# Weaving the sums of target ranges between the slot tiles in layers 2 to 4 of a graph network

### What does this kernel compute?

```python
def gated(x):                      # two rounds, layers 0 and 1 of the kernel
    h = relu(x @ proj.T + b)
    for l in range(2):
        trans = einsum('nh,tdh->tnd', h, edge_W[l])
        agg = segment_sum(trans[edge_type, src], dst, 3125)
        h = relu(gru_cell(agg, h, ...))
    return h @ out_w.T + out_b

def relational(x):                 # three rounds, layers 2, 3 and 4 of the kernel
    res = h = x @ res_w + res_b    # h of the first round is x itself
    for W, root, b in ...:
        xw = einsum('nd,rdo->rno', h, W)
        msg = xw[etype, src] / max(counts[etype, dst], 1)
        h = res + relu(segment_sum(msg, dst, 3125) + h @ root + b)
    return h

def gcn(x):                        # layer 5: symmetric degree norm, sum over rows, @ W.T + b
def mlp(x):                        # means of edge attributes by target and by sender, two matmuls
```

### Which lines change?

All engines now walk one common list, `plan(k)`. In layers 2 to 4, the list puts a range's sum one round behind the last tile that it needs: `LIMITS` says how many ranges have all their slots in the tiles of the first 1, 2, 3, 4 and 5 rounds, the sums of a round's ranges are spread over the 25 tiles of the next round, `LAG` = 5 tiles later, and they come three ranges in a row. GpSimd starts to gather a round's ranges when that round is stored, instead of the whole layer. The ranges of the last round are summed after the tiles. Layer 1 keeps its order. A test on the device checks that `LIMITS` holds for the input; otherwise the general path runs, as before for other limits.

With it go these: the `agg_rows` buffer no longer serves to stage attributes, which now lie in weights and buffers that are free; the scatter of attributes is divided anew over the layers (96, 128, 88, 88 and 16 instructions in layers 1 to 4 and after, where it was 0, 168, 104, 104 and 40), some ahead of the gathers and then one per three gathers; the loads of inverse counts, two ahead of a layer's second tile before, are issued at tiles 10 and 18; the degree reductions are divided over layers 2, 3 and 4 (40, 40, 45 tiles, where it was 65 and 60); and the target lanes are made in the layer norm between layers 1 and 2. One more list row is stored and read in the making of the gather indices.

```diff
-AT = {2: range(0, 21), 3: range(21, 34), 4: range(34, 47), 5: range(47, 52)}
+AT = {1: range(0, 12), 2: range(12, 28), 3: range(28, 39), 4: range(39, 50), 5: range(50, 52)}
+AT_FIRST = {1: 32, 2: 80, 3: 40, 4: 40}
+WIDE = G * TC
+LIMITS = (24, 57, 95, 131, NW)
+LAG = 5
...
+        def plan(k):
+
+            at = [(i, 0, "tile", i) for i in range(NQ)]
+            for v in range(NW):
+                turn = next(r for r, limit in enumerate(LIMITS) if v < limit)
+                first = LIMITS[turn - 1] if turn else 0
+                step = TB / (LIMITS[turn] - first)
+                at.append((NQ + v if k == 1 else (turn + 1) * TB + LAG + (v // 3 * 3 + 2 - first) * step, 1, "sums", v))
+            return [(kind, n) for _, _, kind, n in sorted(at)]
...
+                if k == 2:
+                    eng.wait_ge(q("lanes_ready"), 2)
+                    eng.dma_start(targets_d.rearrange("(a r) p -> r a p", a=5), trow_u8[0:NWP * 4 // 5])\
+                       .then_inc(q("lanes_stored"), 16)
+                for kind, i in plan(k):
+                    if kind == "sums":
+                        if k >= 2 and i >= GW and i % GW == 5 and i // GW + 1 < NGRP:
+                            after(eng, "agg_evac", k, 4 * (i // GW))
+                            inv_load(i // GW + 1)
+                        continue
                     after(eng, "x1_evac", k, i + 1)
                     if k == 1:
                         eng.wait_ge(q("code_put"), i + 1)
@@ -485,22 +514,25 @@
                        .then_inc(q(f"x1_stored_{i % XS}"), 16)
                     if i % QS == 0 and i // QS + NS - 1 < TB:
                         lanes_load(k, i // QS + NS - 1)
-                    if k >= 2 and i == 0:
-                        for gi in range(2):
-                            inv_load(gi)
-                    if k == 2 and i == 20 * QS:
-                        eng.wait_ge(q("lanes_ready"), 2)
-                        eng.dma_start(targets_d.rearrange("(a r) p -> r a p", a=5), trow_u8[0:NWP * 4 // 5])\
-                           .then_inc(q("lanes_stored"), 16)
+                    if k >= 2 and i in (10, 18):
+                        inv_load((i - 10) // 8)
                 if k == 1:
                     eng.wait_ge(q("inv_ready"), INV_PIECES)
                     eng.dma_start(inv_d, acc[TYPE_ROWS, 0:NU]).then_inc(q("inv_stored"), 16)
-                else:
-                    for gi in range(2, NGRP):
-                        after(eng, "agg_evac", k, 4 * (gi - 1))
-                        inv_load(gi)
                 after(eng, "acc_evac", k, NGRP)
                 general(k)
+                if k < 4:
+                    attrs_sent(eng, k)
+                if k == 1:
+                    attr_load(attrs_0, AT[2][:6])
+                    eng.wait_ge(q("attr_loaded"), 48)
+                    after(eng, "gru_h", 1, NCH)
+                    attr_load(attrs_1, AT[2][6:])
+                if k == 2:
+                    attr_load(attrs_1, AT[3])
+                if k == 3:
+                    attr_load(attrs_0, AT[5])
+                    attr_load(attrs_1, AT[4])
...
+            for n in range(AT_FIRST[1]):
+                send_attrs(1, n)
             for i in range(NQ):
                 if i >= XS:
                     slot_wait(eng, "x1_stored", XS, 1, NQ, i - XS)
                 eng.tensor_copy(xs[:, i % XS, 4 * P:RECORD_COLS], code[:, 4 * i:4 * i + 4]).then_inc(q("code_put"), 1)
-            eng.wait_ge(q("rows_cleared"), 32)
+                if i % 2 == 0:
+                    send_attrs(1, AT_FIRST[1] + i // 2)
+            send_attrs(1, AT_FIRST[1] + (NQ + 1) // 2)
+            attrs_sent(eng, 1)
             eng.wait_ge(q("idx_ready"), PIECES)
             for k in range(1, 5):
                 if k >= 2:
-                    send_attrs(k, spare)
-                for i in range(NQ - XS, NQ):
-                    slot_wait(eng, "x1_stored", XS, k, NQ, i)
+                    for n in range(AT_FIRST[k]):
+                        send_attrs(k, n)
                 for v in range(NW):
+                    if k == 1 and v == 0:
+                        for i in range(NQ - XS, NQ):
+                            slot_wait(eng, "x1_stored", XS, k, NQ, i)
+                    if k >= 2 and v in (0,) + LIMITS:
+                        done = TB * (((0,) + LIMITS).index(v) + 1)
+                        for i in range(done - XS, done):
+                            slot_wait(eng, "x1_stored", XS, k, NQ, i)
                     if v >= RS:
                         after(eng, "win_mm", k, v - RS + 1)
                     rows_of(rec[:, v % RS, :], x1_d[0:RECS + 1, :], idx[:, v:v + 1], q(f"rec_got_{v % RS}"))
+                    if k >= 2 and v % 3 == 1 and AT_FIRST[k] + v // 3 < G * len(AT[k]):
+                        send_attrs(k, AT_FIRST[k] + v // 3)
                 after(eng, "acc_evac", k, NGRP)
                 eng.wait_ge(q("bad_known"), 1)
                 general(k)
...
+            def sum_window(k, v):
+                i = v // 3
+                if v % 3 == 0 and i >= 2:
+                    after(eng, "agg_evac", k, i - 1)
+                after(eng, "dhot", k, v + 1)
+                slot_wait(eng, "rec_got", RS, k, NW, v)
+                for j in range(4):
+                    last = mm(ps[:, 4 + i % 2, (v % 3) * WT:(v % 3 + 1) * WT], rec[:, v % RS, j * P:(j + 1) * P],
+                              dhot[:, v % DS, j * WT:(j + 1) * WT], start=j == 0, stop=j == 3)
+                last.then_inc(q("win_mm"), 1)
+                if v % GW == 4 and v >= GW:
+                    transform(k, v // GW - 1)
+
+            def layer(k):
+                for kind, n in plan(k):
+                    if kind == "tile":
+                        spread_slots(k, n)
+                    else:
+                        sum_window(k, n)
...
+            eng.wait_ge(q("targets_known"), 1)
+            for a in range(5):
+                last = mm(ps[0:NWP * 4 // 5, 7 if a < 4 else 3, a % 4 * P:(a % 4 + 1) * P],
+                          place[:, a * (NWP * 4 // 5):(a + 1) * (NWP * 4 // 5)], wt("ident"), start=True, stop=True)
+            last.then_inc(q("lanes_mm"), 1)
+            eng.wait_ge(q("lanes_ready"), 2)
...
-                    for gi in range(NGRP):
+                    for kind, n in plan(k):
+                        if kind == "tile":
+                            keep_tile(n)
+                        elif n % GW == 4 and n >= GW:
+                            keep_sums(n // GW - 1)
+                    for gi in range((NW - 5) // GW, NGRP):
...
-                beside = {1: [(20 + 4 * a, list_piece, a) for a in range(PIECES)] + [(69, judge)]
-                             + [(78 + 4 * a, invert_counts, a) for a in range(INV_PIECES)],
-                          2: [(14 * QS, target_lanes), (16 * QS, target_places), (18 * QS, keep_targets)]}.get(k, [])
+                beside = {1: [(20 + 4 * a, invert_counts, a) for a in range(INV_PIECES)] + [(60, judge)]
+                             + [(66 + 4 * a, list_piece, a) for a in range(PIECES)]}.get(k, [])
...
-                    if k == (2 if s_ < 13 else 3):
+                    if k == (2 if s_ < 8 else 3 if s_ < 16 else 4):
...
+                if i == 1:
+                    target_codes()
+                if i == 3:
+                    target_nodes()
+                if i == 5:
+                    target_lanes()
+            keep_targets()
             ln_invert(0)
+            target_places()
```

More of the change, by code:

```diff
@@ L278, in graph_kernel @@
                 sums = three("sums", [P, 2, P + A])
-                amark = three("amark", [P, len(AT[5]) * G * TC])
             with ExitStack() as general_buffers:
@@ L321, in graph_kernel @@
         none_f = spare[:, 3 * 512:3 * 512 + NTILE]
-        pos_all = spare[:, 0:TB * NWP].rearrange("p (s v) -> p s v", v=NWP)
+        pos_all = spare[:, 0:(TB + 1) * NWP].rearrange("p (s v) -> p s v", v=NWP)
+        attrs_0 = w[:, 0:6 * WIDE]
+        attrs_1 = w[:, W_AT["edge1_0"]:W_AT["out"]]
+        attrs_2 = rec[:].rearrange("p a b -> p (a b)")
         org_all = tmp_flat[:, 0:TB * NWP].rearrange("p (s v) -> p s v", v=NWP)
@@ L422, in record_put, with attr_rows @@
             eng.wait_ge(q(f"rec_got_{s}"), 16 * (4 * len(range(s, NW, RS)) + v // XO + 1))
+        def attr_rows(k, n):
+            buf = attrs_0 if k == 5 or k < 3 and n < 6 else attrs_2 if k == 1 else attrs_1
+            n -= 6 if k < 3 and n >= 6 else 0
+            return buf[:, n * WIDE:(n + 1) * WIDE]
+        def plan(k):
[6 more added lines that the diff above has]
+            return [(kind, n) for _, _, kind, n in sorted(at)]
         def attrs_sent(eng, k):
@@ L469, in inv_load, with attr_load @@
                    .then_inc(q(f"inv_loaded_{gi % 2}"), 16)
-            def attr_load(k, buf):
-                g0, n = AT[k][0], len(AT[k])
-                eng.dma_start(buf[:, 0:n * G * TC], mark_d[:, g0 * G * TC:(g0 + n) * G * TC]).then_inc(q("attr_loaded"), 16)
```

(90 more changed lines are left out.)

9 lines of the change are left out of this document (4 added, 5 removed).

### Where does the old version spend its time?

The page is one execution under the profiler, slowest core; times in us unless marked ns, Lnnn a source line. Parts: engine busy times, 40 slices in busy tenths (PEclk is TensorE's granted clock), DMA queues, the critical chain, the costliest instruction groups (busy, mean ns, idle before and its releaser), DMA issues.

```text
span 2797.1 us, 46110 instructions
## 1 busy us (share of the span) xinstructions
PE 2460.6 (88%) x15920; PEld 2184.9 (78%) x15920; DVE 1852.3 (66%) x6119; ACT 853.3 (31%) x1498; POOL 1586.2 (57%) x1706
## 2 busy tenths in 40 slices
PE   7798888877879998887999887999889998887999
PEld 3587777755779994777999877999878997787896
DVE  4887777765768785775776487776446775343784
ACT  2576666643441113342000441001440001344001
POOL 0777777740126665777665674664766665777000
PEclk9899999999999999999999999999999998899999
DMA  8422222214886661688776996776997772577891
GB/s 287 124 64 63 62 62 63 63 31 150 270 261 181 174 175 48 196 259 258 213 234 187 285 286 201 236 233 186 306 291 216 224 224 75 196 255 236 252 265 44
DMA packets 271228, 520.09 MB, mean 186 GB/s; under 512 B 61966, under 2 KB 115520, under 8 KB 270083
## 3 DMA queue, kind: packets, MB, share of 16 engines
q1 hardware_dynamic: 184763, 289.41, 33.8%
q0 software_dynamic: 86224, 227.59, 27.5%
HBM read 323.85 MB, written 192.99 MB: 185 GB/s over the span
## 4 chain that ended last, share of the span: by engine, by line
PE 38%; DMA 20%; POOL 19%; DVE 10%; issue 8%; ACT 3%; SPq 0%; DVEq 0%; POOLq 0%; ACTq 0%
PE ps L846 13%; POOL msg L590 11%; DMA chunks<-xs 9%; DMA rec<-chunks,idx 6%; PE ps L832 6%; POOL rec L590 5%; PE ps L1044 5%; DMA chunks<-xo,put_idx 3%; DVE shot L1716 3%; PE ps L821 3%; DVE deg_part L1720 3%; PE ps L717 2%; POOL chunks L661 2%; POOL attributes L597 1%; PE ps L1020 1%
## 5 line engine op out<-in xcount | busy, mean ns | idle before, releaser
L590 POOL DMA_INDIRECT rec<-chunks,idx x596 | 585.7, 983 | 346.5 <-PE ps L846 176.2
L846 PE MATMUL ps<-dhot,rec 128*128 128x168 f32 x4768 | 717.2, 310 | 63.5 <-DMA rec<-chunks,idx 46.9
L846 PEld LDWEIGHTS ps<-dhot,rec 128*128 128x128 f32 x4768 | 694.0, 192 | 85.0 <-issue 42.3
L1736 DVE TENSOR_SCALAR dhot<-iota,dcode 128x168 f32<-128x168 f32 x2384 | 576.3, 310 | 68.1 <-PE ps L846 49.2
L821 PE MATMUL ps<-hrow,shot 126*128 126x128 f32 x4000 | 509.4, 283 | 87.2 <-ACT xs L1145 42.4
L821 PEld LDWEIGHTS ps<-hrow,shot 126*128 126x128 f32 x4000 | 474.1, 195 | 122.1 <-ACT xs L1145 68.4
L590 POOL DMA_INDIRECT msg<-messages,idx_buf x416 | 401.0, 964 | 195.7 <-issue 194.8
L597 POOL DMA_INDIRECT attributes<-agg_rows,rank_to x376 | 383.3, 1019 | 186.0 <-issue 117.9
L1145 ACT ACTIVATE xs<-ps 128x512 f32<-128x512 f32 x500 | 292.8, 597 | 318.8 <-PE ps L821 166.8
L1716 DVE TENSOR_SCALAR shot<-srow,lane_no 126x512 f32<-126x512 uint8 x500 | 239.5, 499 | 205.8 <-PE ps L821 113.0
L1154 ACT ACTIVATE acc<-ps,bias 128x252 f32<-128x252 f32 (+1 forms) x39 | 18.0, 462 | 706.2 <-PE ps L835 706.2
(11 more groups left out here) (284 smaller groups left out, 2606.2 us busy)
## 6 DMA issues: line engine op xcount, KB each, us to landing
chunks<-xs SPq DMA_DIRECT2D x375, 256.0 KB
tmp<-inverse_counts SPq DMA_DIRECT2D x36, 1008.0 KB, 10.0
chunks<-xs SPq DMA_DIRECT2D x125, 258.0 KB
srow<-lanes_of_slots SPq DMA_DIRECT2D x100, 320.0 KB, 5.1
grec<-chunks SPq DMA_DIRECT2D x125, 256.0 KB
messages<-big SPq DMA_DIRECT2D x25, 504.0 KB
trow<-lanes_of_targets SPq DMA_DIRECT2D x30, 320.0 KB, 4.0
rec<-chunks,idx POOLq DMA_INDIRECT x596, 3.9
```

The source lines that it names most:

```text
L590: eng.indirect_dma_start(buf, None, table, bass.IndirectOffsetOnAxis(ap=index, axis=0)).then_inc(sem, 16)
L846: last = mm(ps[:, 4 + i % 2, (v % 3) * WT:(v % 3 + 1) * WT], rec[:, v % RS, j * P:(j + 1) * P], dhot[:, v % DS, j * WT:(j + 1) * WT], star ...
L1736: last = vec.tensor_scalar(dhot[:, v % DS, j * WT:(j + 1) * WT], iota[:, 0:WT], dcode[:, v, j:j + 1], None, ALU.is_equal)
```

### How long did it take before?

| what | value |
|---|---|
| time, median of 3 runs | 2808.03 us (2797.8 to 2809.99) |
| the profiled execution | 2798.94 us |
| its span in the trace | 2797.1 us |
| busy PE / PEld / DVE / ACT / POOL | 88% / 78% / 66% / 31% / 57% |
| mean granted clock of TensorE | 0.963 |
| DMA traffic | 520.09 MB, mean 186 GB/s |

### Faster or slower?

Change in run time: -3.2%.

| | before | after |
|---|---|---|
| time, median of 8 runs each | 2806.96 us (2797.8 to 2811.1) | 2712.79 us (2711.52 to 2719.82) |
| ratio | | 0.9676, 95% interval 0.966 to 0.9693 |
| span in the trace | 2797.1 us | 2717.2 us |
| layers 2 to 4 in the trace | 1194.1 us | 1100.4 us |
| mean granted clock of TensorE | 0.963 | 0.958 |

The change made the kernel 94 us faster; 2746 us were forecast. The two traces differ by 79.9 us only, since the profiled run of before (2798.94 us) is one of its faster ones and that of after (2719.42 us) one of its slower ones.

A forecast was written before the change was run, and what follows sets the result against it. TensorE was taken to bound layers 2 to 4, though not all the time. Idle time back (60 us) and moved inverse loads (10), against layer norm (5) and layer 1 (3), summed to 62 us: 2808 to 2746, between 2700 and 2800 us.

The forecast's parts named there:

- The idle time: Layers 2 to 4: some 38 us a layer lost, clock included; 18 us stay idle, 20 come back, 60 in three.
- the clock: Layer 3, slice in which the phase changes: granted clock of 0.83, worth about 5 us more that can come back.
- TensorE's work as fixed: Layers 2 to 4: the work on TensorE stays the same, so only idle time and reduced clock can come back.
- near TensorE's own pace: Where sums and degree reductions meet: VectorE has four dhot of 305 ns a range and 685 ns a reduction.
- The gap between the phases: Layer 3, slice in which the phase changes: 8.8 us lost, counted in the 38 us a layer.
- The wait for the first gathers: Start of gathers in a layer: a store and a gather must land, against five tiles of slack, about 5 us.
- The first tiles, which run alone: Start of each layer: the first round and five tiles, about 36 us, still run alone against the stores.
- The layer norm with the target lanes in it: Layer norm between layers 1 and 2: lanes moved there cost about 5 us that were partly hidden.
- Layer 1 with its scatters: Layer 1: the scatters placed there cost about 3 us.
- The later place of the inverse loads: First stores of layers 2 to 4: loads moved away, worth perhaps 10 of the 36 us that three waits cost.
- The way to slower: Layers 2 to 4: saturated DMA doubles landings, triples wait 1 us; 150 us against 60 won, about 2860 us; slower 0.11.

### Why was the prediction right, and what in it was off?

**The cause.** Most of the gain is the weave. With the old order of tiles and sums put back, all scatters ahead of the gathers as before, and everything else of the change kept, the kernel took 2789.08 us (ratio to the kernel before 0.9957, 0.9936 to 0.9979). The change stands at 2712.79 us (0.9676, 0.966 to 0.9693). So the weave, with the scatters between the gathers that it makes room for, is worth about 79 of the 94 us, and the rest of the rearrangement about 12 to 15.

**Direction and range: right.** The forecast was that TensorE, which bounds layers 2 to 4, would get back idle time that each phase alone could not fill. It forecast 62 us of gain, in a range of 2700 to 2800 us; 94 were measured. The time falls in the range because two misses have opposite signs: less idle time came back than was summed up, and 45 us of busy time came that the sum did not hold.

**The idle time was sized about right, the clock was not.** The forecast had about 33 us of idle time a layer before, and 5 us more for a reduced clock; it kept 18 us, so that 20 us a layer came back, 60 in three. In the traces TensorE is idle for 115.2 us of layers 2 to 4 before, and for 66.9 us after: 38.4 us a layer became 22.3, and 48 us came back in three. The clock gave nothing. Its mean over layers 2 to 4 was 0.97 before and after: in layer 3, the slice with the change of phase had 0.83 before, and the slice with the first gathers (1550 to 1580 us) has 0.77 after.

**The term that was left out is the busy time.** The forecast took TensorE's work as fixed, so that only idle time and the reduced clock could come back. The same matmuls, but for 1.3 us of the target lanes that moved out, were busy for 1078.9 us before and 1033.5 us after, and those 45 us were not in the sum. If each matmul record of the two traces is counted only until the next one starts, the tiles have 388 us before and 352 us after, the sums 528 and 523 us, and the weights 131 and 128 us. So 36 of the 45 us lie in the tiles. A tile alone and three tiles in a row show how. First the chain of the kernel before, at the end of the slot phase of layer 3, where VectorE's reductions pace the tiles:
```profile
1696.87 0.70 DVE deg_part L1720
1698.29 1.14 PE ps L821 x8
```
then the changed kernel:
```profile
1586.68 2.68 PE ps L865 x24
1589.36 3.42 PE ps L889 x24
```
A tile's eight matmul records (its four float32 matmuls leave two each) take 1.14 us from start to end when they stand alone; in an unbroken stream they take 2.68 / 3 = 0.89 us. One record lasts 275 ns, but in the stream the next starts 2.68 / 24 = 0.112 us after it. Behind the last record of a burst that overlap is missing, and the row counts its full length as busy. In the end of the slot phase before, a tile came each 1.3 us, so its pause showed as 0.2 us idle and 0.25 us of longer busy time. Such breaks in TensorE's row fell from 203 before to 58 after in layers 2 to 4. A range shows the same: 1.38 us when it follows a wait, 3.42 / 3 = 1.14 us in the stream. That the busy time before held slack could be read from the instruction counts inside the slot phase: 228 records in 27.20 us busy in the slice from 1580 us, 180 records in 25.25 us in the slice from 1670 us, so 0.119 and 0.140 us each for the same matmuls. Slices of different phases can't be compared like this, since a record of the sums or of the weights takes longer.

The Trainium skill says, in "Perfetto Trace Analysis", section "Identifying the Most-Contended Engine", that the busy share of the matmuls is not a good measure of how close TensorE is to its limit, because matmuls are pipelined, and names the busy share of the weight loads as a better one. These traces agree: 4% of the busy time went away with no matmul removed, and the weight loads' share of layers 2 to 4 rose from 86% (1023.3 of 1194.1 us) to 92% (1007.4 of 1100.4 us). The page adds that pipelined instructions look smaller in a trace; here it was the broken bursts that looked larger.

**What the weave fills.** In the slot phase before, tiles waited for stores at a DMA share of 1.02, or for VectorE, which spends 0.50 us on a one-hot and 0.70 us on a reduction for each tile with one. In the sum phase, gathers of 1.3 us each from GpSimd, and 5 us until they land, held the ranges back at times. The tiles lost more. An estimate for layer 3 before, from the stream prices above: 125 tiles at 0.89 us are 112 us and took 153; 149 ranges at 1.14 us and their weights (3.82 us for twelve ranges) are 218 us and took 239. With three tiles and three ranges taking turns, every six pieces take TensorE 2.68 + 3.42 = 6.10 us and the weights' share, three gathers and one scatter take GpSimd 4 x 1.3 = 5.2 us, and neither stores nor reductions are the longest any more: in layer 3, TensorE waits for gathers 4.0 us in total from 1575 us to the end. Over layers 2 to 4 its waits for stores and one-hots ahead of tiles fell from 59.9 to 12.6 us. Its waits for gathers fell from 46.9 to 38.9 us only, 29.6 of them the three first waits. VectorE is not far behind: while the reductions of layer 3 run it is busy for 94.9 of 104 us, near TensorE's own pace, as was forecast.

**The gap between the phases: wrong reason.** The forecast counted the slice in which the phase changes, 8.8 us idle with a clock of 0.83, as part of what comes back. With the old order and six records gathered ahead, the gap was gone and the time was not: 2788.87 us against 2789.08 us. Behind the gap stood the pace of the gathers. Of what was tried, only tiles between the sums helped.

**The wait for the first gathers: too small.** It was put at 5 us for a store and a gather to land. It was 5.8 us in layer 2 but 11.0 and 12.8 us in layers 3 and 4, where GpSimd still had attribute scatters of 1.3 us each in front of the gather (six in layer 3, seven in layer 4). With 24 scatters instead of 40 ahead the waits fell to 2.8 and 5.8 us and layers 2 to 4 to 1092.1 us, from 1100.4. The scatters of layer 3 were late as well: GpSimd had waited 17.4 us for the load of their attributes, which ended at 1513 us. An earlier load might clear the way too; that was not tried.

The first tiles, which run alone, were 33 and not the 30 of the forecast, since a range's sum is put behind the third of its three. They took 42 us in layer 3 (1515.6 to 1557.8), where the forecast had 36, and 33 x 0.89 = 29 us would be TensorE's own pace. With 7.5 us idle among these tiles and 11.0 us behind them, these two stretches hold most of the time that TensorE still waits in layer 3.

**The scatters: a condition that was not seen.** One scatter per three gathers costs next to nothing in the weave, where TensorE waits 4.0 us for gathers in the woven part of layer 3. With the same scatters and the old order the kernel took 2932.58 us, about 140 us more than with the old order and all scatters ahead: GpSimd, at 5.2 us for three ranges, was then the longest, against 3.42 + 0.95 us on TensorE. So these scatters need the weave. The weave with all scatters ahead was not run.

**The small terms.** The layer norm with the target lanes in it got 7.1 us longer; 5 were forecast. Layer 1 with its scatters ended 2 us later, 3 were forecast. The later place of the inverse loads, forecast at 10 us, measured 4 to 7 us and is not clear of zero: with the loads put back behind the first tile the kernel took 2719.97 us (0.9694, 0.967 to 0.9718), and layers 2 to 4 took 3.7 us more.

**The way to slower did not come.** The forecast feared that stores and gathers together would double each landing and cost 1 us at each three ranges, 150 us, and gave the outcome as 2860 us; set against 60 won, its own terms give 2808 + 150 - 60, about 2900 us. The DMA share over layers 2 to 4 rose from 0.79 to 0.85, and the median gather landed in 5.0 us instead of 4.6. Six record buffers covered that.

**Open.** Why the old order with the other moves is 12 us faster than the kernel before was not taken apart. By the traces, its layer 2 took 384.7 us instead of 397.5, layer 3 5.4 us less and layer 4 7.1 us more. The degree reductions were moved in just that direction (65, 60 and 0 tiles before, 40, 40 and 45 after), which makes them the first candidate; the scatters and target lanes moved out of layer 2 are others. Whether three ranges in a row are better than one at a time was not tried. The last part of the kernel got 4.5 us longer in the trace, at a clock of 0.90 instead of 0.92, and nothing here explains it.

### What carries over to other kernels?

When two phases share TensorE and each is paced by something else (stores and VectorE here, gathers there), take turns between them in small groups; closing the gap at the border alone gave nothing here, because the pace behind it stayed. Size the gain by what the matmuls take in an unbroken stretch of the same kind, not by idle time alone: broken bursts look busy. And before a helper's instructions go among the gathers, add up that engine's period per group, with and without the weave.

### What did the runs show of the hardware?

A tile's eight matmul records (126x128 by 126x128, float32) took 1.14 us alone and 0.89 us in a stream, at a granted clock of 1.00 in both. In layer 3, the busy time per matmul record of the tiles was 128.4 us / 996 = 0.129 us with the phases apart and all scatters ahead, and 85.1 us / 705 = 0.121 us woven. The stream itself has 0.112 us, since this view takes the tiles' rows by themselves and counts the full length of the last record at each change to sums:
```profile
L861 PE MATMUL ps<-hrow,shot 126*128 126x128 f32 x996 | 128.4, 284 | 16.7 <-DVE shot L1782 6.9 <-ACT xs L1193 5.0 <-issue 4.6
```
```profile
L865 PE MATMUL ps<-hrow,shot 126*128 126x128 f32 x705 | 85.1, 275 | 0.0
```
After a gap of 7 us in a slice of 10 the granted clock of that slice was 0.61, and a range that took 1.38 us after a wait at a granted clock of 1.00 took 2.58 us in a slice granted 0.67. In the stretches looked at, GpSimd issued indirect DMAs one in about 1.3 us at best (mostly 0.95 to 1.05 us busy and 0.30 us between two), gathers of 258 KB and scatters of 64 bytes a row alike.
